# The subtraction of the scores' maximum: from GpSimd to VectorE

## The chip, the cores and the metric

The kernel runs on one core of a Trainium2 chip. TensorE (PE) multiplies, VectorE (DVE), ScalarE (ACT) and GpSimd (POOL) work elementwise, and SyncE (SP) issues most transfers. Each engine goes through its own instructions in the order in which they are written, and waits on semaphores for the others. The metric is the device time of one execution in microseconds (us); lower is better.

## The reference

Two transformer layers, each with a conditioning block and a feed-forward block, work on x of 32 sequences x 32 tokens x 128 channels, in float32. Layer 0 has two mixtures of experts. Layer 1 begins with an attention of 16 heads with one shared key and value head and one additional "null" key, so that each token has 33 scores per head, and ends with a mixture of 8 experts (hidden width 512, of which 2 are chosen for a token). The change lies in the attention's softmax:

```
sim = jnp.einsum('bhid,bjd->bhij', q, k) * SCALE
sim = sim + attn_bias
sim = jnp.where(causal, neg, sim)
attn = jax.nn.softmax(sim, axis=-1)
out = jnp.einsum('bhij,bjd->bhid', attn, v)
out = out.transpose(0, 2, 1, 3).reshape(b, n, HEADS * DIM_HEAD)
return ln(out @ Wout, g_out)
```

The softmax subtracts the largest of the 33 scores of a head from each of them before it takes the exponential.

## The kernel before

The 1024 tokens lie in 8 tiles of 128 partitions. A tile's scores are 128 x 528 numbers (16 heads x 33 keys). They live in `s_buf`, the exponentials in `e_buf` and the normed probabilities in `p_buf`, each with two buffers, for even and odd tiles. These three are parts of one large tensor, `arena2`, and so the profile calls all of them "arena". The maxima are `smax` and the sums `ssum`.

The attention stage is a pipeline over t, the tile, written out for each engine by hand. For tile t the work is:

- TensorE multiplies queries and keys (`scores`, L1137).
- VectorE adds the bias (`scored`, L1641, one input from PSUM and one from SBUF) and finds the maximum of each head (L1644, raises `v_max`).
- GpSimd subtracts the maximum in place (`subtract`, L588, raises `pool_sub`).
- ScalarE takes the exponential (`exps`, L794).
- VectorE sums (`summed`, L1651), takes the reciprocal (L1652, raises `v_rs`) and makes the null key's share (L1656).
- GpSimd multiplies with the reciprocal (`probs`, L597, raises `pool_prob`).
- VectorE transposes in blocks of 32 (`turned_probs`, L1663), TensorE multiplies with the values (`values`, L1190), ScalarE copies (L779), and TensorE projects (`project`, L1202 and L1203).
- VectorE takes the statistics of the result (`projected`, L1669 to L1675), GpSimd makes 1/std of them (`both_rstd`, L615 to L618), VectorE norms (`input_normed`, L1681).

GpSimd also splits weights for the experts that follow: `split_w2` (L603) in its rounds 1 and 2, and `low_w1` (L537, L539) in round 3. In round 6 it makes the low part of the first half's activations (`low_half`, L609), for which TensorE's first matmul of the experts waits. VectorE's round t is

```
summed(t + 1); scored(t + 2)       # scored up to t = 5
input_normed(t - 2)                # from t = 2
turned_probs(t + 1)
projected(t - 1)                   # from t = 1
```

and GpSimd's round t is `probs(t + 1)`, `subtract(t + 2)`, `both_rstd(t - 1)`, then the splits named above. Ahead of the rounds stand `scored(0)`, `scored(1)`, `summed(0)` and `turned_probs(0)` on VectorE, and `subtract(0)`, `subtract(1)` and `probs(0)` on GpSimd. In round 0, VectorE also has a small addition (`first_bias`, L1494) that waits for TensorE's `shift_bias` (L1010).

`link` in the code raises a semaphore and waits for it on the same engine, so that the next instruction finds the result of the last.

Of the kernel before, what the change touches and what calls it, by code (L numbers as in the profile page):

```python
# [24 lines left out]
ALU = mybir.AluOpType  # L25
# [3 lines left out]
P = 128  # L29
SEQ, LEN = 32, 32  # L30
TOK = SEQ * LEN
TILES = TOK // P
# [10 lines left out]
HEADS, DH = 16, 64  # L43
HB = HEADS // 2
KEYS = LEN + 1
# [20 lines left out]
def two_layers(nc, a, out):  # L66
# [5 lines left out]
    with ctx:  # L72
        def sb(name, shape, dt=f32):
            return ctx.enter_context(nc.sbuf_tensor(name, shape, dt))

        def sem(name):
            return ctx.enter_context(nc.semaphore(name))
# [85 lines left out]
        smax = sb("smax", [P, 2, HEADS])  # L163
# [50 lines left out]
        s_buf = arena2[:, 6720:7776].rearrange("p (r h k) -> p r h k", r=2, h=HEADS)  # L214
# [42 lines left out]
        v_res = sem("v_res")  # L257
        pe_b1 = sem("pe_b1")
        act_lg = sem("act_lg")
        pool_sub = sem("pool_sub")  # L260
        pool_prob = sem("pool_prob")
        pool_bias = sem("pool_bias")
        pool_k = sem("pool_k")
# [76 lines left out]
        v_max = sem("v_max")  # L340
# [112 lines left out]
        def _(pool):  # L453
# [128 lines left out]
            pool.tensor_tensor(k_tok, k_tok, s_dup[:, :].unsqueeze(1).broadcast_to([P, TILES + 1, DH]), ALU.mult)\  # L582
                .then_inc(pool_k, 1)

            def subtract(t):

                pool.wait_ge(v_max, t + 1)
                pool.tensor_tensor(s_buf[:, t % 2], s_buf[:, t % 2],  # L588
                                   smax[:, t % 2, :].unsqueeze(2).broadcast_to([P, HEADS, KEYS]), ALU.subtract)\
                    .then_inc(pool_sub, 1)  # L590

            def probs(t):

                pool.wait_ge(v_rs, t + 1)
                if t >= 2:
                    pool.wait_ge(v_pT, t - 1)
                pool.tensor_tensor(p_buf[:, t % 2], e_buf[:, t % 2, :, 0:LEN],  # L597
                                   ssum[:, t % 2, :].unsqueeze(2).broadcast_to([P, HEADS, LEN]), ALU.mult)\
                    .then_inc(pool_prob, 1)
# [17 lines left out]
                link(pool.tensor_tensor(var2[:, t, 1:2], var2[:, t, 1:2], mv_g[:, t, 1:2], ALU.add))  # L617
                pool.tensor_tensor(rstd2[:, t, :], var2[:, t, :], half_neg[:, 0:2], ALU.pow).then_inc(pool_rstd, 1)  # L618

            subtract(0)  # L620
            subtract(1)
            probs(0)
            for t in range(TILES + 1):
                if t + 1 < TILES:
                    probs(t + 1)
                if t + 2 < TILES:
                    subtract(t + 2)
                if t >= 1:
                    both_rstd(t - 1)
                if t in (1, 2):  # L630
                    split_w2(t - 1)
                if t == 3:
                    low_w1(M_EXP - 1)
                if t == 6:
                    low_half(0)
# [7 lines left out]
        def _(act):  # L643
# [143 lines left out]
                act.activation(w2_hi[e % 2], w_stage[:, e * M_FF:(e + 1) * M_FF], ACT.Copy).then_inc(act_w2, 1)  # L787

            def exps(t):
                act.wait_ge(pool_sub, t + 1)  # L790
                if t >= 2:
                    act.wait_ge(pool_prob, t - 1)
                    act.wait_ge(v_pn, t - 1)
                act.activation(e_buf[:, t % 2], s_buf[:, t % 2], ACT.Exp).then_inc(act_pexp, 1)  # L794
# [487 lines left out]
        def _(dve):  # L1282
            n_chain = [0]

            def link(ins):

                n_chain[0] += 1
                ins.then_inc(v_chain, 1)
                dve.wait_ge(v_chain, n_chain[0])
# [344 lines left out]
            def scored(t):  # L1634

                dve.wait_ge(pe_sim, t + 1)
                if t >= 2:
                    dve.wait_ge(act_pexp, t - 1)
                if t >= 5:
                    dve.wait_ge(pool_bias, BPT + t - 4)  # L1640
                link(dve.tensor_tensor(s_buf[:, t % 2].rearrange("p (g h) k -> p g (h k)", g=2),  # L1641
                                       ps[:, 2 * (t % 2):2 * (t % 2) + 2, 0:8 * KEYS],
                                       att_bias[:, t].rearrange("p (g h) k -> p g (h k)", g=2), ALU.add))
                dve.tensor_reduce(smax[:, t % 2, :], s_buf[:, t % 2], AX, ALU.max).then_inc(v_max, 1)  # L1644

            def summed(t):

# [185 lines left out]
```

## Time and profile before

| | us |
|---|---|
| median of 3 runs | 281.5 (281.12 to 282.96) |
| profiled execution, its own time | 281.76 |
| its span in the profile | 280.0 |
| busy: PE | 250.6 (90%) |
| busy: DVE | 227.5 (81%) |
| busy: ACT | 144.8 (52%) |
| busy: POOL | 101.1 (36%) |

The span is the stretch from the first to the last instruction; 1.76 us of the profiled execution's own time lie around it. "Busy" leaves out semaphores and waits. The attention's tiles run from about 133 to 181 us of the span, the experts of layer 1 from there to the end. A row of the timeline gives the start, the duration and, in brackets, the idle time in front of it with the instruction that ended the wait. On VectorE the next instruction often starts some 0.08 us before the recorded end of the one before, where it doesn't need its result.

### The profile page before, as it was taken

How to read it: one execution, taken by the hardware profiler on the slowest of the kernel's cores; microseconds unless marked ns; L12 is line 12 of the kernel's file. 1: busy time of each engine (PE TensorE's matmuls, PEld its weight loads, DVE VectorE, ACT ScalarE, POOL GpSimd, SP SyncE). 2: the span in 40 equal slices, each digit the busy share in tenths (PEclk: the TensorE clock that was granted, in tenths of full speed). 3: DMA queues.
4: the chain of work that ended last, by engine and by line, in shares of the span. 5: the costliest groups of instructions: out<-in, count | busy, mean ns of one | idle time of the engine just before them, and what ended most of it. 6: DMA issues, size and time to landing. Idle time of an engine off the chain costs nothing.

```text
span 280.0 us, 5211 instructions
## 1 busy us (share of the span) xinstructions
PE 250.6 (90%) x1876; PEld 200.0 (71%) x1876; DVE 227.5 (81%) x451; ACT 144.8 (52%) x239; POOL 101.1 (36%) x145
## 2 busy tenths in 40 slices
PE   7989998999997866777799879899999999999992
PEld 6767466877896855565668556687888888888882
DVE  7697769767778889888787868779999788878884
ACT  2575332255600333658533436558776877778550
POOL 2898430104386745100447776442012101011000
PEclk9999999999999799999999999999999999999999
DMA  7992701000200050000030010002455000000002
GB/s 168 237 266 28 258 5 37 4 0 6 45 0 2 0 155 0 0 2 0 18 102 2 2 40 1 2 1 69 160 159 218 0 2 1 0 1 2 0 0 76
DMA packets 25017, 14.51 MB, mean 52 GB/s; under 512 B 11808, under 2 KB 21701, under 8 KB 24992
## 3 DMA queue, kind: packets, MB, share of 16 engines
q1 hardware_dynamic: 24448, 13.89, 18.1%
q0 software_dynamic: 544, 0.29, 0.7%
q8 instruction: 15, 0.25, 0.4%
q14 instruction: 10, 0.08, 0.1%
HBM read 13.55 MB, written 0.62 MB: 51 GB/s over the span
## 4 chain that ended last, share of the span: by engine, by line
PE 58%; DVE 27%; POOL 8%; issue 4%; ACT 2%; POOLq 0%; DVEq 0%
PE ps L889 14%; PE ps L891 13%; PE ps L890 13%; PE ps L986 3%; DVE arena L1598 3%; PE ps L1054 3%; DVE n L1589 2%; PE ps L950 2%; PE ps L1010 2%; POOL arena L597 2%; POOL rstd L618 2%; DVE arena L1663 1%; DVE arena L1345 1%; PE ps L898 1%; DVE xc L1671 1%
## 5 line engine op out<-in xcount | busy, mean ns | idle before, releaser
L889 PE MATMUL ps<-act_hi,w_hi 128*128 128x512 f32 x120 | 48.6, 405 | 2.0 <-DVE arena L1438 1.2
L830 ACT ACTIVATE att_bias<-ps,bias 128x512 f32<-128x512 f32 x64 | 43.5, 688 | 12.6 <-PE ps L891 12.5
L891 PE MATMUL ps<-act_hi,w_lo 128*128 128x512 f32 x120 | 47.0, 392 | 0.0
L890 PE MATMUL ps<-act_lo,w_hi 128*128 128x512 f32 x120 | 46.9, 390 | 0.0
L1753 DVE TENSOR_TENSOR g_lo<-att_bias,g_hi 128x1024 fp32r<-128x1024 f32 x32 | 40.9, 1288 | 0.6
L889 PEld LDWEIGHTS ps<-act_hi,w_hi 128*128 128x128 f32 x120 | 22.5, 188 | 7.5 <-issue 2.9
L891 PEld LDWEIGHTS ps<-act_hi,w_lo 128*128 128x128 f32 x120 | 22.5, 188 | 5.2
L890 PEld LDWEIGHTS ps<-act_lo,w_hi 128*128 128x128 f32 x120 | 22.6, 188 | 4.3
L710 ACT ACTIVATE xc<-ps 128x512 f32<-128x512 f32 x18 | 10.8, 598 | 19.1 <-PE ps L891 19.1
L1054 PEld LDWEIGHTS ps<-f_down,arena 128*128 128x128 f32 x144 | 18.8, 202 | 0.5
L648 ACT ACTIVATE act_hi<-act_T 128x512 fp32r<-128x512 f32 x6 | 3.8, 627 | 29.4 <-DVE act_T L1297 18.4
L1054 PE MATMUL ps<-f_down,arena 128*128 128x128 f32 x144 | 18.9, 285 | 0.0
L1395 DVE TENSOR_TENSOR arena<-arena,ps 128x512 f32<-128x512 f32 x24 | 16.1, 684 | 3.4 <-PE ps L950 3.3
L1749 DVE CAST g_hi<-att_bias 128x1024 fp32r<-128x1024 f32 x16 | 11.3, 706 | 8.8 <-ACT att_bias L830 8.7
L1438 DVE TENSOR_TENSOR arena<-xc,ps 128x512 f32<-128x512 f32 x18 | 12.4, 688 | 6.4 <-PE ps L891 6.1
L588 POOL TENSOR_TENSOR arena<-arena,smax 128x528 f32<-128x528 f32 x8 | 8.6, 1080 | 24.4 <-DVE smax L1644 24.4
L837 ACT ACTIVATE g_hi<-att_bias 128x1024 fp32r<-128x1024 f32 x16 | 17.0, 1061 | 0.5
L603 POOL TENSOR_TENSOR w_lo<-w_stage,w_hi 128x512 fp32r<-128x512 f32 x4 | 5.2, 1305 | 31.5 <-ACT w_hi L787 31.5
L506 POOL TENSOR_TENSOR w_lo<-w_stage,w_hi 128x256 fp32r<-128x256 f32 (+1 forms) x16 | 12.7, 819 | 10.7 <-ACT w_hi L654 5.8
L1202 PE MATMUL ps<-w_out,arena 128*128 128x128 f32 x128 | 15.9, 277 | 0.0
L1202 PEld LDWEIGHTS ps<-w_out,arena 128*128 128x128 f32 x128 | 15.0, 192 | 0.6 <-issue 0.2
L1190 PE MATMUL ps<-arena,v_tok 32*64 32x256 f32 x128 | 10.6, 400 | 4.9 <-DVE arena L1663 3.6
(288 smaller groups left out, 594.0 us busy)
## 6 DMA issues: line engine op xcount, KB each, us to landing
arena<-gate_m SPq DMA_DIRECT2D x16, 256.0 KB, 4.8
w_stage<-in_L_ffn_W SPq DMA_DIRECT2D x9, 256.0 KB, 2.9
w_stage<-in_L_ffn_W SPq DMA_DIRECT2D x1, 1792.0 KB, 8.0
x_tok<-in_x SPq DMA_DIRECT2D x2, 256.0 KB, 3.2
w_stage<-in_L_ffn_w_gate SPq DMA_DIRECT2D x1, 512.0 KB, 4.9
w_stage<-in_L_ffn_w_up SPq DMA_DIRECT2D x1, 512.0 KB, 6.6
w_stage<-in_L_cond_Wq SPq DMA_DIRECT2D x1, 512.0 KB, 5.5
f_down<-in_L_ffn_w_down SPq DMA_DIRECT2D x1, 512.0 KB, 5.9
```

Source lines behind the costliest of these rows:

```text
L506: pool.tensor_tensor(c(w_lo), c(w_stage), c(w_hi).bitcast(f32), ALU.subtract).then_inc(pool_lo, 1)
L830: act.activation(gelu[:, k % 2, b, :], bank(b), ACT.Gelu, bias=bias1[:, c:c + 1])\
L837: act.activation(g_hi[:, k % 2, 2:4, :], gelu[:, k % 2, 2:4, :], ACT.Copy).then_inc(act_ghi, 1)
L889: pe.matmul(dst, wh, xh, start=first, stop=False)
L890: pe.matmul(dst, wh, xl, start=False, stop=False)
L891: return pe.matmul(dst, wl, xh, start=False, stop=last)
L1054: return pe.matmul(bank(6 + s)[:, t * P:(t + 1) * P], f_hid[:, b, cols], f_down[:, b, :], start=first, stop=last)
L1202: pe.matmul(bank(6)[:, 0:P], att_T[:, t % 2, b, :], w_out[:, b, :], start=(b == 0), stop=False)
L1395: dve.tensor_tensor(hid[:, q, cols], hid[:, q, cols], bank(4 + i % 2), ALU.mult).then_inc(v_mul, 1)
L1438: dve.tensor_tensor(f_hid[:, b, s * HW:(s + 1) * HW], g_sb[:, n % 2], bank(2 * (n % 2) + 1), ALU.mult)\
L1749: dve.tensor_copy(g_hi[:, k % 2, b, :], gelu[:, k % 2, b, :]).then_inc(v_ghi, 1)
L1753: dve.tensor_tensor(g_lo[:, k % 2, b, :], gelu[:, k % 2, b, :], g_hi[:, k % 2, b, :].bitcast(f32), ALU.subtract).then_inc(v_glo, 1)
```

## The change

The subtraction moves from GpSimd to VectorE, into `scored`, right behind the maximum. VectorE waits for its own maximum first (`v_max`), as `link` does. ScalarE's exponentials wait for `v_sub` in place of `pool_sub`. Nothing else is edited.

```
-            def subtract(t):
-
-                pool.wait_ge(v_max, t + 1)
-                pool.tensor_tensor(s_buf[:, t % 2], s_buf[:, t % 2],
-                                   smax[:, t % 2, :].unsqueeze(2).broadcast_to([P, HEADS, KEYS]), ALU.subtract)\
-                    .then_inc(pool_sub, 1)
...
-            subtract(0)
-            subtract(1)
             probs(0)
             for t in range(TILES + 1):
                 if t + 1 < TILES:
                     probs(t + 1)
-                if t + 2 < TILES:
-                    subtract(t + 2)
...
             def exps(t):
-                act.wait_ge(pool_sub, t + 1)
+                act.wait_ge(v_sub, t + 1)
...
                 dve.tensor_reduce(smax[:, t % 2, :], s_buf[:, t % 2], AX, ALU.max).then_inc(v_max, 1)
+                dve.wait_ge(v_max, t + 1)
+                dve.tensor_tensor(s_buf[:, t % 2], s_buf[:, t % 2],
+                                  smax[:, t % 2, :].unsqueeze(2).broadcast_to([P, HEADS, KEYS]), ALU.subtract)\
+                    .then_inc(v_sub, 1)
```

VectorE in one round of the kernel before, from the sum over the exponentials to the transpose:

```order
L1651 TENSOR_REDUCE ssum<-arena2 128x16
L1652 RECIPROCAL ssum<-ssum 128x16
L1656 TENSOR_TENSOR p_null<-arena2,ssum 128x16
L1641 TENSOR_TENSOR arena2<-ps,att_bias 128x528
L1644 TENSOR_REDUCE smax<-arena2 128x16
L1681 TENSOR_SCALAR arena2<-xc,mv_g,rstd2 128x128
L1663 STREAM_TRANSPOSE arena2<-arena2 128x512
```

and in the same round of the changed kernel, whose lines are numbered anew (L1635 is the subtraction, L1656 the transpose):

```order
L1644 TENSOR_REDUCE ssum<-arena2 128x16
L1645 RECIPROCAL ssum<-ssum 128x16
L1649 TENSOR_TENSOR p_null<-arena2,ssum 128x16
L1630 TENSOR_TENSOR arena2<-ps,att_bias 128x528
L1633 TENSOR_REDUCE smax<-arena2 128x16
L1635 TENSOR_TENSOR arena2<-arena2,smax 128x528
L1674 TENSOR_SCALAR arena2<-xc,mv_g,rstd2 128x128
L1656 STREAM_TRANSPOSE arena2<-arena2 128x512
```

The subtraction stands between the maximum and the two instructions that follow, and so ahead of the transpose. GpSimd around the first split of W2, in the kernel before:

```order
L597 TENSOR_TENSOR arena2<-arena2,ssum 128x512
L588 TENSOR_TENSOR arena2<-arena2,smax 128x528
L615 TENSOR_TENSOR var2<-mv,eps_t 128x1
L616 TENSOR_TENSOR var2<-var2,eps_t 128x1
L617 TENSOR_TENSOR var2<-var2,mv_g 128x1
L618 TENSOR_TENSOR rstd2<-var2,half_neg 128x2
L603 TENSOR_TENSOR w_lo<-w_stage,w_hi 128x512
L597 TENSOR_TENSOR arena2<-arena2,ssum 128x512
```

and there in the changed kernel (L590 is `probs`, L596 the split):

```order
L590 TENSOR_TENSOR arena2<-arena2,ssum 128x512 x3
L608 TENSOR_TENSOR var2<-mv,eps_t 128x1
L609 TENSOR_TENSOR var2<-var2,eps_t 128x1
L610 TENSOR_TENSOR var2<-var2,mv_g 128x1
L611 TENSOR_TENSOR rstd2<-var2,half_neg 128x2
L596 TENSOR_TENSOR w_lo<-w_stage,w_hi 128x512
L590 TENSOR_TENSOR arena2<-arena2,ssum 128x512
```

The subtraction between `probs` and `both_rstd` is gone; the split is still followed directly by the next `probs`.

## Rows read from the trace of the kernel before

**Rows 1.** The page: the chain that ended last, and the group of the subtraction

```profile
PE 58%; DVE 27%; POOL 8%; issue 4%; ACT 2%; POOLq 0%; DVEq 0%
...
L588 POOL TENSOR_TENSOR arena<-arena,smax 128x528 f32<-128x528 f32 x8 | 8.6, 1080 | 24.4 <-DVE smax L1644 24.4
```

**Rows 2.** Windows (busy us and count of each engine, granted clock): attention, experts

```profile
133.00:181.00 48.00, 42.03 (x773) 31.97 (x773) 36.27 (x87) 22.05 (x44) 30.29 (x45) 1.00 0.09 25
181.00:280.00 99.00, 93.57 (x423) 75.97 (x423) 83.31 (x128) 66.11 (x95) 13.25 (x15) 1.00 0.15 49
```

**Rows 3.** Timeline (start, duration, instruction, idle before): the attention's first tiles

```profile
135.64 0.71 DVE L1641 TENSOR_TENSOR arena<-ps,att_bias 128x528 f32<-128x528 f32 x1 [0.92 <-PE ps L1137]
136.38 0.70 DVE L1644 TENSOR_REDUCE smax<-arena 128x16 f32<-128x528 f32 x1
137.00 0.69 DVE L1651 TENSOR_REDUCE ssum<-arena 128x16 f32<-128x528 f32 x1
137.16 1.08 POOL L588 TENSOR_TENSOR arena<-arena,smax 128x528 f32<-128x528 f32 x1 [1.29 <-DVE smax L1644]
138.20 1.05 POOL L597 TENSOR_TENSOR arena<-arena,ssum 128x512 f32<-128x512 f32 x1
...
143.54 0.17 DVE L1494 TENSOR_TENSOR bias<-ps,vec 128x16 f32<-128x16 f32 x1 [0.49 <-PE ps L1010]
144.30 0.70 DVE L1651 TENSOR_REDUCE ssum<-arena 128x16 f32<-128x528 f32 x1 [0.58 <-ACT arena L794]
145.37 1.05 POOL L597 TENSOR_TENSOR arena<-arena,ssum 128x512 f32<-128x512 f32 x1 [1.78 <-DVE ssum L1652]
148.23 0.30 DVE L1669 BATCH_NORM_STATS2 st<-ps 128x6 f32<-128x128 f32 x1 [0.76 <-PE ps L1203]
```

**Rows 4.** Timeline: VectorE and GpSimd around the first split of W2

```profile
151.24 1.28 POOL L603 TENSOR_TENSOR w_lo<-w_stage,w_hi 128x512 fp32r<-128x512 f32 x1
151.44 0.70 DVE L1644 TENSOR_REDUCE smax<-arena 128x16 f32<-128x528 f32 x1
152.47 1.06 POOL L597 TENSOR_TENSOR arena<-arena,ssum 128x512 f32<-128x512 f32 x1
153.57 0.71 DVE L1663 STREAM_TRANSPOSE arena<-arena 128x512 f32<-128x512 f32 x1 [0.96 <-POOL arena L597]
```

**Rows 5.** Timeline: VectorE and GpSimd around the split of the last W1

```profile
163.08 1.04 POOL L537 TENSOR_TENSOR r_big<-w_stage,vec 128x512 f32<-128x512 f32 x1
163.29 0.70 DVE L1644 TENSOR_REDUCE smax<-arena 128x16 f32<-128x528 f32 x1
...
164.20 1.27 POOL L539 TENSOR_TENSOR w_lo<-r_big,w_hi 128x512 fp32r<-128x512 f32 x1
165.43 1.05 POOL L597 TENSOR_TENSOR arena<-arena,ssum 128x512 f32<-128x512 f32 x1
...
166.51 0.71 DVE L1663 STREAM_TRANSPOSE arena<-arena 128x512 f32<-128x512 f32 x1 [2.26 <-POOL arena L597]
```

**Rows 6.** Timeline: the last round that scores a tile

```profile
170.11 1.05 POOL L597 TENSOR_TENSOR arena<-arena,ssum 128x512 f32<-128x512 f32 x1
170.33 0.70 DVE L1644 TENSOR_REDUCE smax<-arena 128x16 f32<-128x528 f32 x1
...
170.95 0.34 DVE L1681 TENSOR_SCALAR arena<-xc,mv_g,rstd 128x128 f32<-128x128 f32 x1
...
171.20 0.71 DVE L1663 STREAM_TRANSPOSE arena<-arena 128x512 f32<-128x512 f32 x1
```

**Rows 7.** Timeline: VectorE and GpSimd side by side ahead of the attention

```profile
95.28 1.30 POOL L537 TENSOR_TENSOR r_big<-w_stage,vec 128x512 f32<-128x512 f32 x1
96.67 1.60 POOL L539 TENSOR_TENSOR w_lo<-r_big,w_hi 128x512 fp32r<-128x512 f32 x1
...
95.61 1.52 DVE L1570 TENSOR_TENSOR act_lo<-act_T,act_hi 128x512 fp32r<-128x512 f32 x1
```

**Rows 8.** One line's instructions (min/median/max ns): an SBUF addition on VectorE

```profile
L1779 DVE TENSOR_TENSOR k_diag<-k_diag x14: 682/684/692, 205.2 to 274.8; 128x512 f32<-128x512 f32 x14
```

More of the change, by code:

```diff
@@ L259, in two_layers @@
         act_lg = sem("act_lg")
-        pool_sub = sem("pool_sub")
+        v_sub = sem("v_sub")
         pool_prob = sem("pool_prob")
```

## The prediction

> **What bounds the kernel now.** I began with the chain that ended last on the page. TensorE holds 58% of it, VectorE 27% and GpSimd 8% [rows 1]. I then split the span into windows. From 181 us on TensorE is busy for 93.57 of 99 us; in the attention's tiles, from 133 to 181 us, no engine is full: TensorE has 42.03 of 48 us, VectorE 36.27, GpSimd 30.29, ScalarE 22.05 [rows 2]. The granted clock is 1.00 in both, TensorE's upper level of 2.4 GHz, so the clock plays no part in the difference. The reader is to see that the experts behind the attention leave little idle time in which a late start could be caught up. Their first matmul waits for the low part that GpSimd makes in its round 6, which hangs on the attention's tiles. So each us by which the attention's loop gets longer appears in the time almost one for one.
>
> Then I read the timeline of the loop for who waits for whom. In most rounds the loop is this: `projected` on VectorE, then 1/std, a split of weights and `probs` on GpSimd, then the transpose on VectorE, then `projected` again. Around the first split of W2 VectorE sits idle for 0.96 us ahead of the transpose, until `probs` is done [rows 4]; the next round, with the second split, repeats this pattern with the same 0.96. In the round with the split of W1 the idle time is 2.26 us [rows 5]. In the last round that scores a tile there is none: maximum, norm and transpose follow one another directly [rows 6]. GpSimd's subtraction, 8 times 1.08 us, stands in the shadow: it comes behind `probs`, while VectorE transposes and projects, and GpSimd waits again afterwards. That it takes 8.6 us [rows 1] says nothing yet on what its removal gives.
>
> **What a subtraction costs on VectorE.** The trace has no such instruction there. From below: an addition with two SBUF inputs of 512 takes 0.68 us [rows 8]. From above: the bias addition of the same 528, with one input from PSUM, takes 0.71 [rows 3]. I take 0.70, and 0.04 us for the wait on the own maximum (the maximum starts 0.74 behind the start of the 0.71-us addition, whose result it waits for [rows 3]): 0.74 each where VectorE is alone. A duration near GpSimd's 1.08 is excluded by both rows.
>
> **But the two engines get in each other's way.** The 0.68-us kind of instruction took 1.52 us at 95.61, while GpSimd split weights. GpSimd's L537 ended at 96.58 and VectorE's instruction at 97.13, 0.55 behind [rows 7]: it did nearly all its work after GpSimd was through. GpSimd's next instruction, started at 96.67, ended at 98.27, 1.14 behind VectorE's end; it took 1.60 us where the same split takes 1.27 [rows 5, 7]. So they take turns, by whole instructions, and one in the queue is let in between two of GpSimd's. The subtraction has both inputs in SBUF as L1570 has. Scaled from 512 to 528 it ends 0.57 us behind the GpSimd instruction that it meets, and the GpSimd instruction behind it ends its own duration less 0.13 later: 1.14 us for the split of W1, 0.92 for `probs` (1.05).
>
> The Trainium skill ("SBUF — State Buffer", section "Who interferes with whom") says that a DVE instruction with two SBUF inputs contends with a GpSimd instruction that reads SBUF, and that the shared pair is held for the whole instruction. By that rule, the trace agrees, with the 1.52 and 1.60 us above; it gives the same sum as the rows, and without it the first rival's sum would stand.
>
> **The sum, round by round.**
>
> Start. `scored(0)` has 0.92 us of idle time behind it (before 135.64), which hides subtraction 0. The maximum of tile 1 starts at 136.38, its subtraction at 137.12, and the first sum at 137.74 instead of 137.00, since a follower that needs no result starts 0.62 after its predecessor (136.38 to 137.00). From a sum's start to `probs` it is 1.07 us (144.30 to 145.37), so `probs` starts at 138.81 and not at 138.20: **0.61 late** [rows 3]. Before, it was itself held up to 138.24 by the second subtraction on GpSimd; that small gain is in the 0.61. From the first transpose on, TensorE carries this delay through values, `shift_bias` and the first projection without a gap. VectorE's subtractions 2 and 3 add 1.48 to its own 0.61, less the idle times 0.49, 0.58 and 0.76 [rows 3]: 0.26 is left, under TensorE's 0.61. They are hidden.
>
> Two rounds with a split of W2. VectorE's subtraction is ready at 151.44 + 0.70 + 0.04 = 152.18, and GpSimd is in the split until 152.52. The subtraction ends at 153.09 and `probs` at 154.01 instead of 153.53 [rows 4]: **0.48 late, twice, 0.96.** VectorE's own work would fit in its 0.96 us of idle time: 0.74 is less. It is GpSimd's `probs` that is late, and the transpose with it.
>
> The round with the split of W1. Ready at 164.03; GpSimd's first half of the split ends at 164.12, the subtraction at 164.69, the second half at 165.83 instead of 165.47: **0.36 late** [rows 5].
>
> The last round that scores. Ready at 171.07; `probs` ends at 171.16. VectorE has no idle time, so its 0.74 counts in full, plus nothing from the meeting beyond 0.09, some of which overlaps: **0.74 late** [rows 6]. The rounds behind it have no subtraction.
>
> Sum: 0.61 + 0.96 + 0.36 + 0.74 = 2.67 us. The profiled execution, 281.76 us (280.0 of span and 1.76 around it), would become 284.4. It lies 0.3 above the median of 281.5, so for the runs I say **284.2 us**, slower by 0.95%. About 1% is what a measurement of this kernel can tell from no change, and the forecast lies just below it.
>
> Behind the added wait and subtraction VectorE's norm and transpose are queued, and for the transpose TensorE's `values`; that is the delay just counted. ScalarE gets its exponentials about 1 us earlier in these rounds. I cost that at nothing: VectorE takes the next sum only behind `projected`, so the sum doesn't start sooner. No transfer is moved, and SyncE's and GpSimd's queues pass no new wait.
>
> **The rivals.**
>
> *VectorE and GpSimd don't collide here*, because the meeting is missed or the broadcast maximum, 16 numbers, doesn't count as a second input. Then only 0.61 at the start and 0.74 at the end remain, since in the three middle rounds 0.74 fits in 0.96 and 2.26: +1.35, 282.9 us. Against it: the maximum ends while GpSimd is inside its split in two of the rounds [rows 4]. Chance 0.25.
>
> *GpSimd's queued instruction wins each turn.* Then `probs` ends at 153.53 as before and the subtraction 0.57 behind it at 154.10; norm and transpose follow 0.08 earlier and 0.25 later, at 154.27 instead of 153.57: 0.70 in each of the two W2 rounds, and 0.36 to 0.9 around W1. With 0.61 and 0.74 that is 3.1 to 3.7: 284.6 to 285.2 us, over the 1%. Rows 7 show the other order, but only a few times. Chance 0.13.
>
> *The exponential was what the loop waits for*, and an earlier end of the subtraction pays. For it: the sum of tile 2 waited 0.58 us for ScalarE, and `probs(0)` started 0.13 later than 1.07 behind its sum (138.20, not 138.07), behind the second subtraction [rows 3]. If both come back and VectorE hides everything else, 0.7 are gained: 280.8. It decides only if 0.74 us per tile costs VectorE nothing, and against that stands the round without idle time [rows 6]. Chance 0.08.
>
> The Trainium skill ("GPSIMD Engine Reference", sections "3.1 Elementwise — side-by-side cycle accounting" and "4.1 Engine selection") says that VectorE is about twice as fast at two-input elementwise work and should be used for it. The row gives 1.08 against about 0.70; the rule is of the instruction's length, and this last rival is what it would give.
>
> **How the numbers follow.** My own case (delays by turns, 2.2 to 3.2) has 0.46, with most of its error from how exactly the engines meet; the three rivals 0.46 together; 0.08 is left for what I don't see. Half of my own case's spread lies above 1% (284.3), since the forecast is so near: 0.21, with 0.13 of the second rival and 0.06 of the unseen, 0.40 slower. Faster by over 1% (below 278.7) is out of reach of the third rival, 0.02. Within 1%: 0.58. The range reaches from the rival without collisions, less some error, to the second rival's upper end: 282.3 to 285.2.
>
> **What would show it.** Right: VectorE's subtraction takes 0.70 us alone and 0.9 or more where GpSimd splits; `probs` behind the W2 splits takes about 1.5 us from recorded start to end (1.06 now); the transposes there come 0.48 later after `projected` than now; the 0.96 of idle time shrinks but doesn't vanish from the trace; the last scoring round is 0.74 longer; the experts begin about 2.7 us later in the span than at 181. Wrong: subtractions of 0.70 throughout and `probs` at 1.05 (first rival), subtractions that end behind `probs` (second), or sums that start earlier than now behind their `projected` (third). If the experts' part isn't the same length as before, my claim that a delay goes through one for one fails.

## The result, and the profile after

The changed kernel takes 285.3 us in the median of 18 runs (282.21 to 287.21). The kernel before, run beside it, takes 282.3 (279.9 to 284.35, 18 runs). The ratio of the runs that are compared is **1.0092, with a 95% interval of 1.0063 to 1.0122**: slower by about 0.9%. Runs more than 1.5% above the fastest of their kernel are left out of the ratios here and below. On the 281.5 us with which the case began, that is 284.1 us. The two profiled executions lie 2.56 us apart (284.32 and 281.76), their spans 2.5 (282.5 and 280.0).

The page of the changed kernel, first the busy times of all engines, then the chain that ended last, then the group of `probs`:

```profile
PE 250.8 (89%) x1876; PEld 200.0 (71%) x1876; DVE 235.6 (83%) x459; ACT 145.3 (51%) x239; POOL 93.9 (33%) x137
...
PE 60%; DVE 26%; POOL 7%; issue 4%; ACT 2%; POOLq 0%; DVEq 0%
...
L590 POOL TENSOR_TENSOR arena<-arena,ssum 128x512 f32<-128x512 f32 x8 | 9.3, 1166 | 30.7 <-DVE ssum L1645 30.7
```

GpSimd gave 7.2 us away and VectorE took 8.1 more. The eight subtractions are 6.0 of these (eight undisturbed ones of 0.71 would be 5.7), and 2.0 are VectorE's norm, whose eight instructions take 6.8 us in place of 4.8. `probs` took longer too: its mean is 1166 ns, although six of the eight took 1050.

The windows of the attention and of the experts (columns as in [rows 2]):

```profile
133.00:183.50 50.50, 41.67 (x771) 31.58 (x771) 43.88 (x94) 22.70 (x44) 23.13 (x37) 1.00 0.08 23
183.50:282.50 99.00, 93.72 (x423) 76.10 (x423) 83.62 (x129) 66.10 (x95) 13.29 (x16) 0.99 0.15 49
```

Both windows of the experts are cut to 99 us. They hold the same 423 matmuls and nearly the same busy times (TensorE 93.72 us, before 93.57), so the experts' work is as before and the difference lies ahead of them. The timeline of the changed kernel, one stretch for each term of the sum: the start (139.0 to 140.8), the first split of W2 (152.0 to 154.8), the split of W1 (164.7 to 168.6), the last scoring round (173.1 on). Columns as in [rows 3]:

```profile
137.25 0.71 DVE L1635 TENSOR_TENSOR arena<-arena,smax 128x528 f32<-128x528 f32 x1
137.88 0.69 DVE L1644 TENSOR_REDUCE ssum<-arena 128x16 f32<-128x528 f32 x1
138.94 1.05 POOL L590 TENSOR_TENSOR arena<-arena,ssum 128x512 f32<-128x512 f32 x1 [26.09 <-DVE ssum L1645]
140.79 0.66 PE L1179 MATMUL ps<-arena,v_tok 32*64 32x256 f32 x8 [1.55 <-DVE arena L1656]
...
151.98 1.28 POOL L596 TENSOR_TENSOR w_lo<-w_stage,w_hi 128x512 fp32r<-128x512 f32 x1
152.91 0.91 DVE L1635 TENSOR_TENSOR arena<-arena,smax 128x528 f32<-128x528 f32 x1
153.21 1.52 POOL L590 TENSOR_TENSOR arena<-arena,ssum 128x512 f32<-128x512 f32 x1
153.75 1.07 DVE L1674 TENSOR_SCALAR arena<-xc,mv_g,rstd 128x128 f32<-128x128 f32 x1
154.76 0.71 DVE L1656 STREAM_TRANSPOSE arena<-arena 128x512 f32<-128x512 f32 x1
154.87 0.33 PE L1162 MATMUL ps<-ident,arena 128*128 128x128 f32 x1 [1.14 <-DVE arena L1674]
...
164.74 1.04 POOL L537 TENSOR_TENSOR r_big<-w_stage,vec 128x512 f32<-128x512 f32 x1
165.70 0.71 DVE L1635 TENSOR_TENSOR arena<-arena,smax 128x528 f32<-128x528 f32 x1
165.86 1.67 POOL L539 TENSOR_TENSOR w_lo<-r_big,w_hi 128x512 fp32r<-128x512 f32 x1
166.33 1.29 DVE L1674 TENSOR_SCALAR arena<-xc,mv_g,rstd 128x128 f32<-128x128 f32 x1
168.57 0.71 DVE L1656 STREAM_TRANSPOSE arena<-arena 128x512 f32<-128x512 f32 x1 [0.96 <-POOL arena L590]
...
173.13 0.71 DVE L1635 TENSOR_TENSOR arena<-arena,smax 128x528 f32<-128x528 f32 x1
173.76 0.34 DVE L1674 TENSOR_SCALAR arena<-xc,mv_g,rstd 128x128 f32<-128x128 f32 x1
174.01 0.70 DVE L1656 STREAM_TRANSPOSE arena<-arena 128x512 f32<-128x512 f32 x1
```

The subtraction meets the split of W2 and ends at 153.82, 0.56 us behind the split's end (153.26). `probs`, queued directly behind the split, ends at 154.73 and so takes 1.52 us instead of 1.06 [rows 4]. VectorE's norm (L1674) then waits `probs` out and ends 0.09 behind it.

For what follows I measure the attention's stage between the same points in every kernel. They are the start of the last instruction with which VectorE norms the queries (L1587, directly ahead of `scored(0)`), at 132.27 in the changed kernel; the starts T0 to T7 of the eight transposes of the probabilities; and the experts' first cast (at 191.11). The rows of both ends, of the changed kernel:

```profile
132.27 1.23 DVE L1587 TENSOR_TENSOR arena<-ps,rn 128x1024 f32<-128x1024 f32 x1
140.02 0.71 DVE L1656 STREAM_TRANSPOSE arena<-arena 128x512 f32<-128x512 f32 x1 [0.95 <-POOL arena L590]
...
191.11 0.69 DVE L1742 CAST g_hi<-att_bias 128x1024 fp32r<-128x1024 f32 x1
```

All kernels of the study by these points, from their profiles, in us. A star marks an interval that was made longer by a fall of TensorE's granted clock to 0.50, its lower level of 1.2 GHz, for a few us. Two more falls in the stage, at 168 to 173 us in e2 and at 156 to 162 in e9, left their intervals within 0.1 us of those of the other kernels:

| kernel | to T0 | T0–T3 | T3–T4 | T4–T5 | T5–T6 | T6–T7 | to cast | sum |
|---|---|---|---|---|---|---|---|---|
| before | 7.14 | 14.29 | 5.91 | 7.03 | 4.69 | 4.68 | 12.43 | 56.17 |
| changed | 7.75 | 14.74 | 6.39 | 7.42 | 5.44 | 4.67 | 12.43 | 58.84 |
| e3_tiles45 | 7.14 | 14.75 | 6.38 | 7.03 | 4.69 | 5.58* | 12.43 | 58.00 |
| e2_tile7 | 7.14 | 14.28 | 5.91 | 7.03 | 5.43 | 4.76 | 12.43 | 56.98 |
| e1_max_in_psum | 7.75 | 15.86* | 5.91 | 7.04 | 5.44 | 4.66 | 12.44 | 59.10 |
| e8_psum_fill0 | 7.75 | 14.29 | 5.92 | 7.01 | 5.44 | 4.67 | 13.17* | 58.25 |
| e9_after_fill0 | 7.75 | 14.76 | 6.37 | 7.43 | 5.44 | 4.66 | 12.42 | 58.83 |
| e10_psum_fill05 | 7.75 | 14.63 | 5.91 | 7.02 | 5.44 | 4.66 | 12.42 | 57.83 |
| e11_before_fill5 | 7.14 | 14.33 | 5.92 | 7.02 | 4.69 | 4.67 | 12.42 | 56.19 |
| e4_no_sub | 7.00 | 14.29 | 5.91 | 7.04 | 4.69 | 6.49* | 12.43 | 57.85 |
| e5_after_splits | 7.74 | 14.73 | 6.37 | 6.16 | 5.42 | 4.66 | 12.42 | 57.50 |
| e6_before_splits | 7.14 | 13.04 | 4.76 | 4.85 | 5.86 | 4.68 | 12.41 | 52.74 |
| e7_nomax_splits | 6.26 | 13.15 | 4.68 | 4.91 | 5.11 | 5.11 | 12.42 | 51.64 |
| e12_before_splits0 | 7.14 | 14.62* | 4.76 | 4.84 | 5.10 | 5.10 | 12.43 | 53.99 |

The change adds 2.67 us to the stage: 0.61 ahead of T0, 0.45 and 0.48 in the two rounds with a split of W2 (T0–T3, T3–T4), 0.39 in the round with W1 (T4–T5), 0.75 in the last scoring round (T5–T6), and nothing behind it. To come to the 2.5 of the span, 0.13 us are to be added by which the stage itself began later (VectorE's second bias addition at 135.77, [rows 3] at 135.64), and 0.3 taken off behind it. The last rows show this 0.3. A late norm of the attention, in round 7, starts at 179.54 of 280.0 before and at 182.35 of 282.5 now, so 100.46 us are left before and 100.15 now. What catches up the 0.3 was not looked for. First before, then changed:

```profile
179.54 1.28 DVE L1681 TENSOR_SCALAR arena<-xc,mv_g,rstd 128x128 f32<-128x128 f32 x1 [1.62 <-POOL rstd L618]
```

```profile
182.35 1.28 DVE L1674 TENSOR_SCALAR arena<-xc,mv_g,rstd 128x128 f32<-128x128 f32 x1 [1.62 <-POOL rstd L611]
```

### The profile page after: what moved, and what is told of

It reads as the page before. It is cut to its first block, busy times and chain, and to the rows that moved or that the text cites. A ratio compares the mean times of both kernels' runs of the same rounds, so it can differ in the third digit from the quotient of the medians.

```text
span 282.5 us, 5211 instructions
## 1 busy us (share of the span) xinstructions
PE 250.8 (89%) x1876; PEld 200.0 (71%) x1876; DVE 235.6 (83%) x459; ACT 145.3 (51%) x239; POOL 93.9 (33%) x137
## 4 chain that ended last, share of the span: by engine, by line
PE 60%; DVE 26%; POOL 7%; issue 4%; ACT 2%; POOLq 0%; DVEq 0%
PE ps L878 15%; PE ps L880 14%; PE ps L879 14%; PE ps L975 3%; DVE arena L1587 3%; PE ps L1043 3%; DVE n L1578 2%; PE ps L939 2%; PE ps L999 2%; DVE arena L1674 2%; POOL w_lo L506 1%; DVE arena L1656 1%; PE ps L887 1%; POOL arena L590 1%; DVE xc L1664 1%
## 5 line engine op out<-in xcount | busy, mean ns | idle before, releaser
L590 POOL TENSOR_TENSOR arena<-arena,ssum 128x512 f32<-128x512 f32 x8 | 9.3, 1166 | 30.7 <-DVE ssum L1645 30.7
L768 ACT ACTIVATE arena<-ps 128x1024 f32<-128x1024 f32 x8 | 8.2, 1022 | 14.9 <-PE ps L1179 14.9
L596 POOL TENSOR_TENSOR w_lo<-w_stage,w_hi 128x512 fp32r<-128x512 f32 x4 | 5.2, 1306 | 31.5 <-ACT w_hi L776 31.5
```

## The experiments

The theory: in three rounds the delay comes from VectorE and GpSimd taking turns, since the subtraction reads two inputs from SBUF; at both ends of the stage it is the bare length of the subtraction. The rivals: no collision at all, or the exponential as what the loop waits for. Ratios below are of the compared runs, each with its 95% interval; they need not equal the quotient of two medians.

**e3_tiles45: only the subtractions that meet a split of W2.** The kernel before, with the subtraction on VectorE for tiles 4 and 5 alone:

```
+        on_v = (4, 5)
 def subtract(t):
+    if t in on_v:
+        return
 def scored(t):
     dve.tensor_reduce(smax[:, t % 2, :], s_buf[:, t % 2], AX, ALU.max).then_inc(v_max, 1)
+    if t in on_v:
+        dve.wait_ge(v_max, t + 1)
+        dve.tensor_tensor(...subtract...).then_inc(v_sub, 1)
```

> The kernel before, with the subtractions of tiles 4 and 5 alone on VectorE. These are the two rounds with a split of W2. Theory of turns: each transposes 0.46 to 0.48 us later behind its projected than before, 0.93 in all, though VectorE has 0.96 us of idle time for its 0.74; subtraction 0.9, probs 1.5 us. Without turns: no change of the attention's length (under 0.1).

Timeline of this kernel around the first split:

```profile
151.04 0.91 DVE L1653 TENSOR_TENSOR arena<-arena,smax 128x528 f32<-128x528 f32 x1
151.34 1.51 POOL L600 TENSOR_TENSOR arena<-arena,ssum 128x512 f32<-128x512 f32 x1
151.87 1.07 DVE L1692 TENSOR_SCALAR arena<-xc,mv_g,rstd 128x128 f32<-128x128 f32 x1
```

Two subtractions, two delays: 0.46 in T0–T3 and 0.47 in T3–T4, and none elsewhere but for the fall of the clock in T6–T7. VectorE had 0.96 us of idle time in each of these rounds, more than the 0.74 that was put in. The delay is thus not VectorE's load. It is `probs`, which takes 1.51 us. There is one run, of 282.2 us, which at this size says nothing by itself.

**e2_tile7: only the last subtraction.** The same edit with `on_v = (7,)`.

> The kernel before, with the subtraction of tile 7 alone on VectorE, the seven others on GpSimd. My sum's last term alone: the attention ends 0.74 us later (VectorE has no idle time in that round), nothing anywhere else. If the exponential were what the loop waits for, it would end earlier or at the same time.

T5–T6 grows by 0.74 and T6–T7 by 0.08 (here the clock fell, while VectorE had no idle time from T5 to T6 that it could have lengthened), everything ahead is unchanged. Here too there is one run, of 282.95 us. The timeline: the subtraction pushes norm and transpose behind it with no gap.

```profile
171.68 0.71 DVE L1653 TENSOR_TENSOR arena<-arena,smax 128x528 f32<-128x528 f32 x1
172.31 0.34 DVE L1692 TENSOR_SCALAR arena<-xc,mv_g,rstd 128x128 f32<-128x128 f32 x1
172.56 0.70 DVE L1674 STREAM_TRANSPOSE arena<-arena 128x512 f32<-128x512 f32 x1
```

**e1_max_in_psum: the changed kernel without the second SBUF input.** The maxima, 16 numbers for a partition, go to a free corner of the PSUM banks that hold the scores, and TensorE waits for `v_sub` before it writes these banks again:

```
+            def max_ps(t):
+                return bank(2 * (t % 2))[:, 8 * KEYS:8 * KEYS + HEADS]
-                dve.tensor_reduce(smax[:, t % 2, :], s_buf[:, t % 2], AX, ALU.max).then_inc(v_max, 1)
+                dve.tensor_reduce(max_ps(t), s_buf[:, t % 2], AX, ALU.max).then_inc(v_max, 1)
-                                  smax[:, t % 2, :].unsqueeze(2).broadcast_to([P, HEADS, KEYS]), ALU.subtract)\
+                                  max_ps(t).unsqueeze(2).broadcast_to([P, HEADS, KEYS]), ALU.subtract)\
```

> The changed kernel, but the maxima lie in PSUM (16 columns behind the scores in their bank) and no longer in SBUF, so that VectorE's subtraction has one SBUF input like the bias addition; TensorE's next scores wait for the subtraction. Theory of turns (both engines want the same way into SBUF when VectorE reads two SBUF inputs): the subtraction takes 0.71 us also while GpSimd splits (0.91 and 0.89 in the changed kernel), probs takes 1.05 (1.52), and the rounds with splits give back 0.45 + 0.48 + 0.39 = 1.3 us, so that the attention is 1.4 us longer than in the kernel before and not 2.7; time about 0.5% over the kernel before. Rival (GpSimd is slowed by VectorE's being busy at all, or by the order of the instructions): probs stays near 1.5 us and the time near +0.9%. What could add a little: the maximum written to PSUM takes longer or shorter than 0.70.

The subtraction's line in this kernel (min/median/max ns), and `probs` behind the first split of W2:

```profile
L1638 DVE TENSOR_TENSOR arena<-arena,ps x8: 703/703/705, 134.7 to 173.2; 128x528 f32<-128x528 f32 x8
```

```profile
154.34 0.70 DVE L1638 TENSOR_TENSOR arena<-arena,ps 128x528 f32<-128x528 f32 x1
154.63 1.05 POOL L590 TENSOR_TENSOR arena<-arena,ssum 128x512 f32<-128x512 f32 x1
```

The collision is gone: all eight take 703 to 705 ns (707 to 911 in the changed kernel), `probs` takes 1.05, and T3–T4 and T4–T5 are back at 5.91 and 7.04. In these rounds the theory holds. The Trainium skill ("SBUF — State Buffer", section "Who interferes with whom") states that a VectorE instruction with at most one SBUF input stays on its own port pair, unless it runs in a mode that uses two ports; the row of 703 to 705 ns agrees.

The time did not follow. The ratio is 1.0094 (1.0057 to 1.0130; 284.56 us, 11 runs), as slow as the changed kernel, where its rounds promised half. The profile shows where the rest went. Windows of 2 us in this kernel:

```profile
140.00:142.00 2.00, 1.21 (x16) 0.41 (x16) 1.93 (x5) 0.00 (x0) 0.48 (x1) 1.00 0.70 195
142.00:144.00 2.00, 2.00 (x18) 1.96 (x15) 1.93 (x4) 1.39 (x3) 0.57 (x1) 0.75 0.00 0
144.00:146.00 2.00, 2.00 (x49) 1.83 (x52) 1.38 (x4) 0.43 (x1) 0.00 (x0) 0.50 0.49 131
146.00:148.00 2.00, 1.83 (x48) 0.95 (x40) 1.40 (x4) 0.00 (x0) 1.05 (x1) 0.89 0.04 8
```

Behind a wait of TensorE's (1.56 us for the first transpose) the granted clock falls to 0.50, and the same 16 products take 2.77 us here and 1.92 in the changed kernel, whose clock stayed at 1.00 in this stretch. First this kernel, then the changed one:

```profile
142.15 2.77 PE L999 MATMUL ps<-vec,w_stage 128*128 128x96 f32 x16
```

```profile
142.32 1.92 PE L999 MATMUL ps<-vec,w_stage 128*128 128x96 f32 x16
```

T0–T3 is 15.86 instead of 14.29: this one fall cost 1.57 us.

**e8_psum_fill0: the same, with work for TensorE in its wait.** Six products whose result nobody reads stand ahead of the wait for the first transpose:

```
+            fillers = {0: 6}
             def values(t):
-                pe.wait_ge(v_pT, t + 1)
                 if t >= 1:
                     pe.wait_ge(act_attT, t)
+                else:
+                    pe.wait_ge(act_qT, TILES)
+                for _ in range(fillers.get(t, 0)):
+                    pe.matmul(bank(4), w_hi[:, 0:P], w_hi[:, 0:M_FF], start=True, stop=True)
+                pe.wait_ge(v_pT, t + 1)
```

> The changed kernel with the maxima in PSUM, and with six more matmuls of 128x512 on TensorE while it waits for the first transposed tile (1.56 us idle in the trace of that kernel; before, 0.91). Their result is overwritten and used for nothing. In the profile of the kernel with the maxima in PSUM the granted clock fell to 0.50 (1.2 GHz) at 142 to 147 us, behind that wait, and cost some 1.2 us, so that its shorter rounds did not show in the time; its eleven executions all had a mean clock under 0.99. Theory (the longer idle time of TensorE ahead of the first values lets the clock fall): the clock stays at 1.00 there, the mean clock goes to about 0.99, and the time falls by 1 us or more, to about +0.5% over the kernel before. Rival (the falls have nothing to do with this wait): same clocks and +0.9% as without the matmuls.

The ratio is 1.0039 (1.0007 to 1.0071; 282.89 us, 12 runs). In the profile the stage is 56.17 + 0.61 + 0.74 (57.52), plus 0.74 from another fall of the clock around T7 (from about 175 to 179 us). All three middle rounds are those of the kernel before. So the first rival's sum, 1.35 us or 0.48%, is what the change costs once the collisions are taken away, and the run agrees with it. The interval of e1 and that of e8 touch only at 1.0057 to 1.0071. This supports that the clock took what e1 should have given; it doesn't prove it, since each fall can't be followed in runs without a profile.

**e9_after_fill0 and e10_psum_fill05.** The same six products in the changed kernel; and e8 with four more ahead of T5.

> The changed kernel with the same six matmuls in the same wait (1.55 us idle there). Theory: the executions of the changed kernel with a mean clock of 0.98 (ten of eighteen, 285.3 to 287.2 us) get rarer and most lie near those at 0.989 (282.8 to 284.5); median about 284.2, the 2.7 us of the rounds remain: +0.8%. Rival (the falls come elsewhere, in the rounds with splits): no change of the mean clocks, median 285.3.

> As the kernel with the maxima in PSUM and six matmuls ahead of the first values, with four more matmuls ahead of the values of tile 5, in the round with the split of W1, behind which the clock fell in two other profiles (166 to 175 us). If those falls follow the wait of that round, the slow executions vanish altogether: +0.45% over the kernel before, small scatter. If it adds nothing over the first filler, falls in that round are rare here.

e9: 1.0108 (1.0063 to 1.0154; 6 runs), the stage 58.83. Against the changed kernel's 1.0092 nothing can be told apart, and its profile had a fall of the clock (at 156 to 162 us) that cost the stage nothing. It is inconclusive. e10: 1.0025 (0.9992 to 1.0058; 12 runs), the stage 57.83 with the clock at 1.00 throughout. T0–T3 is 0.34 longer than in e8, although the kernels are the same up to there: TensorE came to its last work ahead of the fillers 0.32 later, measured from T0, and the first values wait until the fillers are done. In its ratio e10 is as good as e8 within their intervals, but the expectation that the long executions vanish failed: two of its twelve took 291.06 and 291.23 us, with a mean clock of 0.968, longer than any other execution of the changed kernel or of its variants. They are outside the ratio, and no profile shows where they lost their time.

**e11_before_fill5: fillers in the kernel before.** `fillers = {5: 4}`, and the waits of `values` in the order of e8.

> The kernel before with four matmuls in TensorE's wait of 1.59 us ahead of the values of tile 5. Control: 5 of its 22 executions had a mean clock of 0.976 and took 2 us more. If this wait lets the clock fall, those vanish and the median falls by 0.2 to 0.5 us; else nothing changes. Either way the median at full clock stays at about 282.

This expectation failed: 1.0103 (1.0051 to 1.0155; 6 runs) where no change or a gain was expected. The stage is 56.19, as before. The profiled execution lost its time long ahead of it. The first row is this kernel's, the second that of the kernel before:

```profile
8.00:12.00 4.00, 4.00 (x19) 3.71 (x18) 0.29 (x3) 1.64 (x5) 4.00 (x6) 0.50 1.33 221
```

```profile
8.00:12.00 4.00, 4.00 (x28) 3.55 (x27) 1.99 (x7) 2.43 (x7) 3.94 (x6) 1.00 1.34 222
```

A fall at 8 us can't come from fillers at 160 in the same execution. The profile of e5, a kernel without fillers, shows the same fall:

```profile
8.00:12.00 4.00, 4.00 (x19) 3.71 (x18) 0.29 (x3) 1.66 (x5) 4.00 (x6) 0.50 1.34 224
```

Why all six executions of this kernel had a mean clock of 0.967 to 0.978 stays open.

**e4_no_sub: no subtraction at all.** The kernel before with `subtract` left out and ScalarE waiting for `v_max`. The quotient of the softmax is the same without it, as long as no exponential grows too large; what the kernel leaves out is the guard against that.

```
-            subtract(0)
-            subtract(1)
-                if t + 2 < TILES:
-                    subtract(t + 2)
-                act.wait_ge(pool_sub, t + 1)
+                act.wait_ge(v_max, t + 1)
```

> The kernel before without any subtraction of the maximum: the maximum is still found, the exponential waits for it and is taken of the scores themselves (queries and keys are normed, so the scores stay small and the softmax is the same). It shows what the subtraction on GpSimd cost. My theory: next to nothing, 0.13 us at the start, since it stood in the shadow of the transpose and of projected: 281.4 us against 281.5, ratio 0.999 to 1.0. Rival of the exponential on the path: 0.7 us or more gained (0.13 at the start and 0.58 at the sum of tile 2, and more if the loop waits for it), ratio 0.9975 or less.

This is the most that taking the subtraction off GpSimd could give. T0 comes 0.14 earlier. The next rounds: T1–T2 is 3.74 instead of 4.42, and T2–T3 is 7.48 instead of 6.80, so what one round gains the next gives back. The rest is equal, but for T6–T7, where the clock fell:

```profile
166.00:168.00 2.00, 0.66 (x8) 0.21 (x8) 1.35 (x4) 0.00 (x0) 0.54 (x1) 0.92 0.45 135
168.00:170.00 2.00, 1.86 (x15) 0.89 (x12) 1.86 (x7) 0.37 (x1) 1.06 (x4) 0.50 0.02 5
170.00:172.00 2.00, 2.00 (x12) 2.00 (x11) 1.94 (x4) 1.44 (x3) 1.23 (x2) 0.50 0.00 0
```

The ratio is 1.0024 (0.9990 to 1.0058; 12 runs): no gain that the runs can tell. Eight of the twelve had a mean clock below 0.984, of 22 of the kernel before beside them five, so some tenths of gain could be covered by lower clocks. It is the profile's stage, equal but for T0 and the fall, that says what GpSimd's 8.6 us of subtraction cost the kernel: 0.14 us.

**e5_after_splits and e6_before_splits: the splits moved instead.** In the changed kernel and in the kernel before, the splits go one round later and ahead of `both_rstd`, into a wait of GpSimd's:

```
+                if t in (2, 3):
+                    split_w2(t - 2)
+                if t == 4:
+                    low_w1(M_EXP - 1)
                 if t >= 1:
                     both_rstd(t - 1)
-                if t in (1, 2):
-                    split_w2(t - 1)
-                if t == 3:
-                    low_w1(M_EXP - 1)
```

> The changed kernel, with GpSimd's splits moved: split_w2 in rounds 2 and 3 and low_w1 in round 4, each between probs and both_rstd, where the subtraction used to stand and GpSimd waits over 2 us for VectorE's projected. Theory (turns, and a loop that is VectorE's where GpSimd isn't): no subtraction meets a split any more (0.71 us each), probs takes 1.05, and the rounds that score tiles 4 to 7 all take about 5.4 us (4.69 of VectorE's work and 0.74), where the changed kernel has 6.4, 6.4, 7.4 and 5.4: 3.9 us less, about 281.4 for the changed kernel's 285.3, ratio to the kernel before 0.995 to 0.998. If the splits weren't the cause of the late probs, the rounds keep their length.

> The kernel before (subtraction on GpSimd), with the same splits moved in the same way. GpSimd then has 1.08 + 1.28 in a gap of 2.15 us in two rounds and 1.08 + 2.3 in the third. Theory: rounds of about 4.9, 4.9 and 6.0 us where the kernel before has 5.9, 5.9 and 7.0: 3.1 us less, ratio 0.989; so it beats the moved-split form of the changed kernel by about 2 us, and the subtraction is cheaper on GpSimd also with the collisions gone. Rival (VectorE is the better place once it doesn't collide): the changed kernel's form is as fast or faster.

In the stage e6 did what was expected: it is 52.74, 3.43 shorter (T5–T6, where the split of W1 stands now, is 1.17 longer; the three rounds ahead gain more), and the ratio 0.9936 (0.9915 to 0.9956; five runs, median 278.56 beside 282.20). Expected was 0.989, outside this interval; the two medians lie 1.3% apart, and more runs would be needed to say which is nearer. Its timeline shows `probs`, subtraction and split on GpSimd one behind the other, each at its own length:

```profile
151.55 1.05 POOL L597 TENSOR_TENSOR arena<-arena,ssum 128x512 f32<-128x512 f32 x1
152.56 1.08 POOL L588 TENSOR_TENSOR arena<-arena,smax 128x528 f32<-128x528 f32 x1
153.60 1.28 POOL L603 TENSOR_TENSOR w_lo<-w_stage,w_hi 128x512 fp32r<-128x512 f32 x1
```

e5 did not: the stage lost 1.34 us of an expected 3.9, and the ratio is 1.0046 (0.9992 to 1.0101; seven of ten runs) where 0.995 to 0.998 was expected. Its interval lies above that of e6, so with the splits moved too the subtraction is better left on GpSimd. The profiled execution took 287.44 us; its clock fell from 8 to 18 us, and in the stage it was at 1.00. No subtraction is held up any more (0.707 to 0.709 us each). But now the split starts while VectorE subtracts, ends 1.12 behind it, and the norm has to wait:

```profile
157.08 0.71 DVE L1635 TENSOR_TENSOR arena<-arena,smax 128x528 f32<-128x528 f32 x1
157.16 1.75 POOL L596 TENSOR_TENSOR w_lo<-w_stage,w_hi 128x512 fp32r<-128x512 f32 x1
157.71 1.29 DVE L1674 TENSOR_SCALAR arena<-xc,mv_g,rstd 128x128 f32<-128x128 f32 x1
158.92 0.70 DVE L1656 STREAM_TRANSPOSE arena<-arena 128x512 f32<-128x512 f32 x1
```

1.29 us instead of 0.34, 0.09 behind the split's end (158.91). The collision moved to an instruction with one SBUF tensor as input, which the theory had not counted.

**e7_nomax_splits: the bound.** e6 without maximum and subtraction.

> The kernel before with the splits moved, and neither maximum nor subtraction: the exponential is taken of the scores themselves, which is the same softmax as long as no score is large (queries and keys are normed and scaled by 8 here). VectorE is 0.74 us per tile shorter, GpSimd 1.08. Theory: the loop is then bound by its own chain of transpose, projected, 1/std and probs, 4.68 us a round as in the last rounds of the kernel before, not by either engine's work: 1.2 + 1.2 + 2.3 us less in the three rounds with splits and nothing in the round after, and about 1 at the start (sum of tile 0 earlier by 0.7): 5.5 us less in all, ratio 0.981. If VectorE's work were the bound in those rounds, each would be another 0.7 shorter, 3 us more, ratio 0.970.

0.9898 (0.9869 to 0.9927), the stage 51.64: 4.5 us shorter than before, where 5.5 was expected, and only 1.1 us shorter than e6 with both. Of these 1.1, 0.88 lie ahead of T0. Once the splits are out of the way, the handling of the maximum costs about 1 us, nearly all of it at the start. T5–T6 and T6–T7 are 5.11 each and not the expected 4.68.

**e12_before_splits0: the split of W1 moved to round 0.** e6, with `low_w1` in round 0, where GpSimd waits for 1.78 us [rows 3]:

```
-                if t == 4:
+                if t == 0:
                     low_w1(M_EXP - 1)
```

> The kernel before (subtraction on GpSimd) with the splits of W2 moved ahead of both_rstd in rounds 2 and 3 as in the kernel with moved splits, and the split of the last W1 moved into round 0, behind the subtraction of tile 2, where GpSimd waits 1.8 us for tile 2's sum. Theory: the 1.17 us that this split cost one round in that kernel (5.86 us from transpose to transpose where 4.69 is the rest) are gained, probs of tile 2 comes about 0.5 later, under the 0.76 us that VectorE waits for TensorE there; from the last q_hat to the first gelu cast 51.6 us where the kernel before has 56.2, the kernel with moved splits 52.7: 4.5 us faster than before in the rounds, ratio about 0.984 and the exact softmax kept. If the wait hides less than that, up to 0.5 of it is lost.

The ratio is 0.9833 (0.9785 to 0.9881; median 277.98 of 6 runs, beside 281.99), faster by 1.7%, with maximum and subtraction kept; one of the six runs, of 287.58 us, is not in the ratio. The stage in its profile is 53.99, 2.2 shorter and not 4.5 as expected: T0–T3, with the clock at 0.79 in the mean from 140 to 148, is 14.62 where e6 has 13.04, and T5–T6 and T6–T7 are 5.10 each because TensorE is now what `projected` waits for:

```profile
164.45 0.30 DVE L1669 BATCH_NORM_STATS2 st<-ps 128x6 f32<-128x128 f32 x1 [0.31 <-PE ps L1203]
```

This execution took 279.46, 1.5 more than the median. Against e6 (0.9936) the intervals don't overlap, but the medians are only 0.6 us apart (277.98 and 278.56), and the two were not run side by side. That e12 beats the kernel before is shown; that it beats e6 is likely, not shown.

## Why the prediction was right, and where it was not

The forecast was 284.2 us, +0.95%; measured are +0.92% (0.63 to 1.22), and 2.56 us between the profiled executions where the sum said 2.67.

**What bounds the kernel, and that a delay goes through.** Right. The experts' windows hold the same work in the same time, and the 2.67 of the stage arrive as 2.5 in the span. 0.3 us are caught up behind it; the claim of "one for one" is right to about a tenth.

**The subtraction's price.** 0.70 predicted, 0.707 to 0.708 where it is alone, and 0.04 for the wait on the maximum (136.51 to 137.25 is 0.74). GpSimd's 1.08 for the same work was 1.5 times as long, and this advantage was worth at most 0.14 us: that is what taking the subtraction away altogether gave in e4.

**Turns.** Predicted: the subtraction ends 0.57 behind the split, `probs` its duration less 0.13 behind that (0.92). Measured: 0.56 and 0.91. In the W1 round the same numbers are 0.63 and 1.12, for 0.57 and 1.14. There the subtraction wasn't held up at all: it started 0.08 ahead of the end of GpSimd's L537 (165.78) and took its 0.71. e3 shows the delay with idle time to spare, e1 and e8 take it away with one operand moved to PSUM. The second rival, that GpSimd's queued instruction wins, falls by the same rows: `probs` ends behind the subtraction.

**The terms.** Start 0.61 (predicted 0.61), W2 rounds 0.45 and 0.48 (0.48 each), W1 0.39 (0.36), last scoring round 0.75 (0.74), and the sum 2.67 (2.67). The term for W1 has a slip in it: an undisturbed subtraction that is ready at 164.03 ends at 164.73, and the sum let it end at 164.69. With 164.73 the term is 0.40, and 0.39 was measured. That subtractions 2 and 3 are hidden at the end of the start-up held too, but not at once: T1 comes 3.81 behind T0 (140.02 to 143.83) where it was 3.07, the full 0.74 later, and T2 and T3 make up for it, so that T0–T3 as a whole holds nothing but the W2 term. e8, without collisions, has the 14.29 of before there.

**The rivals.** No collision (+1.35) is not what happened, but it is the price of the change without collisions as far as the runs can tell: 0.48% lies in e8's interval of 0.07 to 0.71%. The exponential on the path is refuted by e4's stage: the 0.58 us that the sum of tile 2 waited for ScalarE come back between T1 and T2, and the next round loses them again.

**What was wrong.** I wrote that the 0.96 of idle time "shrinks but doesn't vanish". In the W1 round 2.26 shrank to 0.96. In the W2 rounds it did vanish: the norm takes 1.07 us and fills it, waiting for `probs`. The step that failed is the assumption that only the subtraction takes turns with GpSimd. The trace of the kernel before had the sign of it. Its norm in this round, which the prediction did not look at, ends at 152.61, 0.09 behind the split:

```profile
152.06 0.55 DVE L1681 TENSOR_SCALAR arena<-xc,mv_g,rstd 128x128 f32<-128x128 f32 x1
```

The Trainium skill ("SBUF — State Buffer", section "Who interferes with whom") lists `tensor_scalar` among the operations that can contend, where their operands meet the conditions of a two-port mode; the 0.55, 1.07 and 1.29 us beside the 0.34 of an undisturbed one agree. Here it cost nothing, since the transpose behind it waited for the same `probs`; TensorE's transposition of the norm waits 1.14 us for it, ahead of scores that nobody was waiting for yet. In e5 it cost most of the gain that I expected.

**What the sum did not have: the clock.** I said that it plays no part, from two windows with a mean of 1.00. For the two profiled executions that holds. For the runs it doesn't quite. Of 69 executions of the kernel before that ran beside the experiments (one more, of 1368 us, is left out), 30 had a mean clock above 0.99, of 18 of the changed kernel one. Below 0.984 the medians are 283.8 and 286.0 us; above, about 281.6 and 284.3. A lower mean clock thus goes with about 2 us more in either kernel, and 8 of 18 executions of the changed kernel had one, 25 of 69 before. This widens the scatter. The changed kernel's median of 285.3 lies 1.1 above the forecast, partly because the kernel before took 282.3 beside it and not the 281.5 that the forecast started from; the rest fits the lower clocks, but that isn't shown. The ratio stays where the sum put it.

## What to carry to other kernels

Before elementwise work is moved to the engine that does it faster, see what it costs where it stands: 8.6 us of GpSimd in the shadow of VectorE cost 0.14, and the same work on VectorE, 5.7 us alone, cost 2.67. Then see what the other engine does at that moment: idle time in a row is not free when the instruction put there has to take turns with the partner, and the partner's next result is what the loop waits for. What helped was to move the work that nobody waits for (the splits) out of the loop's path, into a wait.

## What the runs showed of the hardware that was not expected

- VectorE's norm, 128x128 in float32 with one SBUF tensor and two numbers for each partition, is held up by GpSimd as two-input instructions are: 0.34 us alone, up to 1.29 beside a split, ending 0.09 behind GpSimd's instruction each time (152.61, 154.82, 167.62 in the two kernels).
- A small operand decides it: the same subtraction with its 16 maxima in PSUM takes 0.703 to 0.705 us, also beside GpSimd's split and `probs` (154.34 to 155.04 in e1), and these are not lengthened either.
- TensorE's granted clock fell to 0.50 for some us behind its waits, but not in every execution with the same wait: at 140 to 142 us TensorE was busy for 1.21 of 2 us in e1, whose clock fell next, and for 1.05 in the changed kernel, whose clock stayed at 1.00. In e12 it fell behind a wait of 0.91 us, which the kernel before has too. The falls cost 1.57 (e1), 0.74 (e8), 0.9 (e3, T6–T7) and 1.8 us (e4, T6–T7), and nothing where TensorE wasn't what the others waited for (e9, and 0.08 at most in e2). What decides in which execution it falls stays open.
